# A graph network on one core: chunk one-hots by scalar_tensor_tensor, low one-hots on ScalarE, and a shorter ring

**Profiler page.** One profiled execution on the slowest core, in us unless ns is written; L12 is line 12 of the kernel. 1 busy time (PEld: TensorE's weight loads), 2 busy tenths in 40 slices (PEclk: granted clock), 3 DMA queues, 4 the chain that ended last, 5 costly groups with the idle time before them and its releaser, 6 DMA issues.

```text
span 3119.2 us, 48029 instructions
## 1 busy us (share of the span) xinstructions
PE 2541.5 (81%) x16231; PEld 2221.3 (71%) x16231; DVE 2148.1 (69%) x4255; ACT 948.7 (30%) x1116; POOL 1623.3 (52%) x1631
## 2 busy tenths in 40 slices
PE   4677878877787877787777778777999999999995
PEld 4666767776676777676666767665788888888884
DVE  8767767677766767677776767777798854454446
ACT  1112222222222222222212222225555554455441
POOL 7777777777777777777777777762000000000000
PEclk9777777777767777867777777878999999999997
DMA  6344444444444444444444444433233333423333
GB/s 218 111 119 123 125 126 124 125 123 127 124 119 126 123 127 123 126 123 123 123 124 126 123 124 124 125 110 103 106 132 151 142 121 121 162 102 147 136 142 83
DMA packets 145435, 394.67 MB, mean 127 GB/s; under 512 B 36829, under 2 KB 100153, under 8 KB 139817
## 3 DMA queue, kind: packets, MB, share of 16 engines
q1 hardware_dynamic: 93356, 278.06, 24.8%
q0 software_dynamic: 50176, 102.50, 14.6%
q10 hardware_dynamic: 1662, 10.97, 0.9%
HBM read 286.59 MB, written 104.80 MB: 125 GB/s over the span
## 4 chain that ended last, share of the span: by engine, by line
POOL 51%; PE 29%; issue 16%; DVE 2%; ACT 1%; DMA 1%; DVEq 0%; SPq 0%; ACTq 0%
POOL work L671 50%; PE psE L966 13%; PE psA L966 13%; PE psA L937 1%; ACT wide L776 0%; PE psA L906 0%; DVE z L1206 0%; PE psE L894 0%; PE psA L894 0%; DVE stats L1196 0%; DMA idx<-in_src_slots 0%; DMA work<-in_x_flat,idx 0%; ACT z L743 0%; PE psA L860 0%; PE psA L985 0%
## 5 line engine op out<-in xcount | busy, mean ns | idle before, releaser
L671 POOL DMA_INDIRECT work<-in_x_flat,idx x1568 | 1595.0, 1017 | 485.6 <-issue 477.1
L832 PE MATMUL psE<-we,work 65*128 65x128 f32 x3136 | 594.9, 368 | 469.1 <-DVE work L1094 406.8
L832 PEld LDWEIGHTS psE<-we,work 65*128 65x128 f32 x3136 | 548.9, 271 | 489.2 <-DMA work<-in_edge_cols 382.6
L1094 DVE TENSOR_TENSOR work<-psE,work 128x1024 f32<-128x1024 f32 x196 | 239.9, 1224 | 554.9 <-DMA work<-in_x_flat,idx 554.1
L860 PE MATMUL psA<-z 128*128 128x245 bf16 x3136 | 581.0, 354 | 0.0
L1114 DVE TENSOR_SCALAR z<-iota_c,key,scale 128x490 bf16<-128x490 f16 x1568 | 554.5, 414 | 21.6 <-DVE z L1106 0.9
L717 ACT ACTIVATE work<-psA 128x490 int32 x392 | 226.9, 579 | 899.3 <-PE psA L860 887.0
L966 PE MATMUL psE<-wide,halves 128*128 128x500 f32 (+1 forms) x2058 | 447.4, 375 | 5.7 <-ACT halves L785 5.3
L846 PEld LDWEIGHTS psS<-onehot,work 128*128 128x128 f32 x3136 | 416.1, 214 | 40.2 <-issue 34.4
L846 PE MATMUL psS<-onehot,work 128*128 128x72 f32 x3136 | 419.2, 292 | 22.2 <-DVE acc L1126 22.1
L704 ACT ACTIVATE work<-work 128x1024 f32<-128x1024 f32 x196 | 207.2, 1057 | 736.7 <-DVE work L1094 736.7
(11 more groups left out here) (160 smaller groups left out, 1299.3 us busy)
## 6 DMA issues: line engine op xcount, KB each, us to landing
counts<-adjacency SPq DMA_DIRECT2D x36, 3062.5 KB, 9.8
adjacency<-work SPq DMA_DIRECT2D x392, 245.0 KB
work<-in_edge_cols SPq DMA_DIRECT2D x196, 256.0 KB
work<-in_x_flat,idx POOLq DMA_INDIRECT x1568
counts<-adjacency SPq DMA_DIRECT2D x3, 1592.5 KB, 6.2
acc<-in_x_cols ACTq DMA_DIRECT2D x1, 3136.0 KB, 23.1
xn<-in_x_rows ACTq DMA_DIRECT2D x1, 3136.0 KB, 32.4
x_spill<-xn SPq DMA_DIRECT2D x12, 256.0 KB, 2.3
```

Source lines behind the costliest of these rows:

```text
L671: gp.indirect_dma_start(gath[0:size(g), g % R, j, :], None, x_flat[:, :], bass.IndirectOffsetOnAxis(ap=idx[0:size(g), g, j:j + 1], axis=0) ...
L832: mm = pe.matmul(psE0[0:n, j, :], eaT[0:FE + 1, g % RE, j, 0:n], we[:, :], start=True, stop=True)
L1094: ve.tensor_tensor(gath[0:n, g % R, :, :], psE0[0:n, :, :], gath[0:n, g % R, :, :], ALU.add).then_inc(sum_ok, 1)
```

**Starting point.**

| quantity | value |
|---|---|
| time, median of 3 runs | 3133.21 us (3130.27 to 3134.54) |
| time of the profiled execution | 3121.01 us |
| span of the profiled execution | 3119.2 us |
| GpSimd busy | 1623.3 us, 52% |
| TensorE matmul busy | 2541.5 us, 81% |
| VectorE busy | 2148.1 us, 69% |
| ScalarE busy | 948.7 us, 30% |
| first and last gather | 10.2 us, 2087.4 us |
| chain of waits, share of GpSimd, PE, issue | 51%, 29%, 16% |

**Task.**

```python
edge_index = jnp.stack([src, dst])
# layer 0: gather x[src], add the edge product, relu, sum by dst, MLP
m = jax.nn.relu(edge_feats @ W_e + b_e + node_feats[src])
agg = jax.ops.segment_sum(m, dst, num_segments=n)
z = (agg + (1.0 + eps) * node_feats) @ W1 + b1
...
x = _layernorm(x + z @ W2 + b2)
# layer 1: three GCN layers, h = relu(D^-1/2 (A + I) D^-1/2 (h @ W) + b)
x = _layernorm(x + gcn(x, edge_index))
```

**Patch.** The chunk one-hot is made by scalar_tensor_tensor, with the scale as a broadcast tensor operand, where it was tensor_scalar with two scalars. The low one-hot moves from VectorE to ScalarE, as relu(1 - |low - i|): eight Abs instructions of 128 elements and one Relu of 1024, two steps ahead. Its column of keys becomes float32. The ring of chunk one-hots shrinks from 32 to 24 entries (three steps), and the copied banks ("taken") move into the space set free. TensorE waits for the low one-hots itself, and ScalarE waits for the last take-apart ahead of the MLP.

```diff
-RB = 32
+RB = 24
-        low2 = sb("low2", [P, CH], F16)
-        work = sb("work", [P, 9574])
+        low2 = sb("low2", [P, CH])
+        work = sb("work", [P, 7614])
...
-        taken_at = full_at + SLOTS * 2 * HC
-        taken = work[:, taken_at:taken_at + TAKEN * 2 * HC].bitcast(I32).rearrange("p (s n) -> p s n", s=TAKEN)
+        taken_at = RB * HC + LB * J * P // 2
+        taken = zf[:, taken_at:taken_at + TAKEN * 2 * HC].bitcast(I32).rearrange("p (s n) -> p s n", s=TAKEN)
...
+            def low_hots(s):
+                if s >= LB:
+                    act.wait_ge(chunk_mm, HQ * (s - LB + 1))
+                for q in range(J):
+                    ins = act.activation(lows[:, s % LB, q, :], iota_c[:, 0:P], ACT.Abs, bias=low2[:, J * s + q:J * s + q + 1], scale=-1.0)
+                ins.then_inc(off_ok, 1)
+                act.wait_ge(off_ok, s + 1)
+                act.activation(lows[:, s % LB, :, :], lows[:, s % LB, :, :], ACT.Relu, bias=1.0, scale=-1.0).then_inc(low_ok, 1)
+
+            act.wait_ge(lows_in, 1)
+            for s in range(2):
+                low_hots(s)
             act.wait_ge(tab_in, 48)
             for s in range(G):
...
-                for i in range(HQ):
-                    evacuate(HQ * s + i, at[i])
+                evacuate(HQ * s, at[0])
+                if s + 2 < G:
+                    low_hots(s + 2)
+                evacuate(HQ * s + 1, at[1])
...
+            act.wait_ge(apart_ok, HQ * G)
...
             def chunk_pair(p, even_at, odd_at, clear_at):
+                if p % HP == 0:
+                    pe.wait_ge(low_ok, p // HP + 1)
                 pe.wait_ge(chunk_ok, 2 * p + 2)
...
-            def low_hots(s):
-                if s >= LB:
-                    ve.wait_ge(chunk_mm, HQ * (s - LB + 1))
-                ve.tensor_tensor(lows[:, s % LB, :, :], low2[:, J * s:J * s + J].unsqueeze(2).to_broadcast([P, J, P]),
-                                 iota_c[:, 0:P].unsqueeze(1).to_broadcast([P, J, P]), ALU.is_equal).then_inc(low_ok, 1)
-
             def chunk_hot(k):
                 if k >= RB:
                     ve.wait_ge(chunk_mm, (k - RB) // 4 + 1)
-                if k % J == 0:
-                    ve.wait_ge(low_ok, k // J + 1)
-                ve.tensor_scalar(hot[:, k % RB, :], iota_c[:, :], key[:, k:k + 1], scale[:, k:k + 1], ALU.is_equal, ALU.mult).then_inc(chunk_ok, 1)
+                ve.scalar_tensor_tensor(hot[:, k % RB, :], iota_c[:, :], key[:, k:k + 1], scale[:, k:k + 1].to_broadcast([P, 2 * HC]),
+                                        ALU.is_equal, ALU.mult).then_inc(chunk_ok, 1)
...
-            low_hots(0)
...
-                    low_hots(s + 1)
```

More of the change, by code:

```diff
@@ L182, in build @@
         full = work[:, full_at:full_at + SLOTS * 2 * HC].bitcast(U16).rearrange("p (s b h n) -> p s b h n", s=SLOTS, b=2, h=2)
-        taken_at = full_at + SLOTS * 2 * HC
-        taken = work[:, taken_at:taken_at + TAKEN * 2 * HC].bitcast(I32).rearrange("p (s n) -> p s n", s=TAKEN)
+        taken_at = RB * HC + LB * J * P // 2
+        taken = zf[:, taken_at:taken_at + TAKEN * 2 * HC].bitcast(I32).rearrange("p (s n) -> p s n", s=TAKEN)
         taken_low = taken.bitcast(U16).rearrange("p s (b n two) -> p s b n two", b=2, two=2)[:, :, :, :, 0]
-        assert taken_at + TAKEN * 2 * HC <= 9574 and RB * HC + LB * J * P // 2 <= 10112
+        assert full_at + SLOTS * 2 * HC <= 7614 and taken_at + TAKEN * 2 * HC <= 10112
         wide_at = dead_at
@@ L225, in build @@
         low_ok = sem("low_ok")
+        lows_in = sem("lows_in")
+        off_ok = sem("off_ok")
         rel_ok = sem("rel_ok")
@@ L1059, in _ @@
             link(ve.tensor_scalar(raw_hi, src_c, 0, P - 1, ALU.logical_shift_right, ALU.bitwise_and))
-            link(ve.tensor_copy(low2[:, :], raw_hi))
+            ve.tensor_copy(low2[:, :], raw_hi).then_inc(lows_in, 1)
             ve.wait_ge(slots_in, 16)
```

**Forecast.** GpSimd's 1568 gathers were taken to set the pace, with 0.5 us of excess a step, about 100 us over 196 steps. About half going, 0.25 us x 196 = 50 us, gave 3083 us, range 3040 to 3128.

**After the run.** The edit cost 0.62% of the run time.

The kernel became slower: 3149.13 us median of 10 runs (3145.03 to 3154.1), against 3129.88 us of the kernel before (3123.36 to 3134.54). The ratio is 1.0062, with a 95% interval of 1.0052 to 1.0072. The profiled execution has a span of 3144.0 us, 24.8 us more than before; the medians differ by 19 us.

What follows compares the result with a forecast made beforehand.

Steps and rivals of the forecast that it cites:

- GpSimd sets the pace, and a step has about 0.5 us of waits in it: Gathers on GpSimd: a step of eight takes 10.47 us against 9.9 undisturbed, an excess of about 100 us over 196 steps.
- As scalar_tensor_tensor I expect the slow rate, and no blocking of GpSimd: Chunk one-hots on VectorE: 0.58 us each instead of 0.354, no longer holding up the gathers.
- Half of the excess would go, 50 us: Gathers: take-apart instructions keep blocking, so about half the excess goes, 0.25 us x 196 steps = 50 us.
- The low one-hots leave VectorE: Low one-hots move to ScalarE, taking 1.22 us a step off VectorE's 7.5 us.
- scalar_tensor_tensor at 0.58 us, scaled from the low one-hot by elements: Chunk one-hot on VectorE: 1.217 x 490/1024 = 0.58 us, bringing VectorE to 8.1 of 10.2 us a step.
- ScalarE, the ring of 24 and the new waits cost nothing: ScalarE gains 5.8 us on 2.2 a step, below the step; the ring leaves two steps before reuse, so nothing waits there.
- The way to end slower that I named: VectorE: scalar_tensor_tensor takes about 0.9 us, needing 10.7 us a step plus waits for rows; kernel about 3190 us; slower 0.11.

**Why the prediction was wrong.**

The forecast was 3083 us, 50 us faster (range 3040 to 3128 us). The measured outcome, 19 us slower, comes from the chunk one-hot's new form: after the change the 740 steady gathers that started inside it took a mean of 1.050 us, while before the 417 inside the old form took 0.954 us. The 1568 gathers, one after another on GpSimd, set the pace; they were busy for 24.2 us more (1595.0 to 1619.2 us) and the profiled span is 24.8 us longer. The excess below is the gathers' time above the 0.94 us of an undisturbed one, in the steady part of the trace (100 to 2080 us). With tensor_scalar put back for the chunk one-hots and nothing else, the changed kernel took 3113.1 us, less than the 3134.2 us before on the same chip. With a chunk one-hot as long as the new one (715 against 720 ns) but streaming one tensor, it took 3061.8 us (3134.2 before), and the 754 steady gathers that started inside such an instruction took a mean of 0.943 us; with scalar_tensor_tensor it was the 1.050 us.

Point by point:

- **GpSimd sets the pace, and a step has about 0.5 us of waits in it: right.** In every kernel here the change in the gathers' summed duration is that in the span, within 3 us: +24.2 and +24.8 us after the change, -61.5 and -58.8 us with the long one-tensor instruction.
- **"As scalar_tensor_tensor I expect the slow rate, and no blocking of GpSimd": this step failed.** The slow rate came (0.660 us busy for 490 elements, where tensor_scalar had 0.354), the rest did not. I took the blocking to come from fast instructions alone, the chunk one-hots and the take-apart. The trace of before already told against it: 143 steady gathers started inside the low one-hot, at a slow rate (1.217 us for 1024 elements) with two tensors from SBUF, and took a mean of 1.225 us, while the 417 inside the fast chunk one-hot took 0.954 us. The addition of the rows, also slow (1.224 us for 1024) and with two tensors but one of them in PSUM, delayed none (185 gathers, 0.944 us). The window one-hot, with two tensors from SBUF, was like the low one-hot (31 gathers, 1.238 us). Among these slow instructions of the trace of before, the place of the operands told the ones that delayed gathers from the one that did not; why it should was not tested. The fast take-apart, with one tensor, does delay gathers (350, 1.061 us), as I had it.
- **Half of the excess would go, 50 us: wrong in sign.** In the steady part the excess over 0.94 us went from 106 to 132 us: 41 us left with the low one-hots, 81 us came with the chunk one-hots, which had cost 6, the take-apart fell from 42 to 31 us, and one gather behind a single long addition of a bias went from 6 to 9 us.
- **The low one-hots leave VectorE: right, but I gave their waits no term of their own.** They held 41 us of the excess. The change without the new chunk one-hot gains 21 us by the times (3134.2 to 3113.1). Its trace, against that of before (9 us below its median), has a span only 9 us shorter, 7 of them in the gathers, and an excess of 104 instead of 106 us: the excess rose in the window one-hots (9 to 33 us) and in the chunk one-hots (6 to 20 us).
- **scalar_tensor_tensor at 0.58 us, scaled from the low one-hot by elements: too small.** It is 0.720 us long and 0.660 us busy, 1.35 ns an element, where the low one-hot had 1.19 (1217 ns for 1024). "One per cycle" in the forecast stands for that 1.19 ns; the traces give times, not cycles. VectorE needs 8.5 us a step where I had 8.1. That alone did not make the kernel slow: with the long one-tensor instruction it needs 8.6 us a step in the fastest kernel of all.
- **ScalarE, the ring of 24 and the new waits cost nothing: held, as far as the trace shows.** They were not undone one by one. ScalarE is busy for 5.5 us of 10.6 a step, and GpSimd's idle time before the gathers stayed at 486 us. The page of the profile does put 34 gathers' idle time down to TensorE, 10.4 us in all, but each is the 0.30 us that stands behind a gather anyway.
- **The way to end slower that I named, a VectorE filled to 10.7 us a step by instructions of 0.9 us, was not the one that came.** It was busy for 8.5 of 10.6 us. The kernel ended slower by a path to which I had given nothing.

The two parts of the change are not independent. With the low one-hots on VectorE, scalar_tensor_tensor costs 170 us (3134.2 to 3304.5); with them on ScalarE it costs about 36 us (3113.1 to 3149.1, from two sets of runs in which the kernel before took 3134.2 and 3129.9). On VectorE the low one-hots stand right behind the take-apart, and there 50 gathers were held through all three instructions, 1.73 us each, 87 us in all.

**What to carry to other kernels.**

Where GpSimd issues gathers and sets the pace, count for each VectorE instruction how many of its tensors it reads from SBUF, not only how fast it runs. Here a per-partition scalar given as a broadcast tensor made a second one, and a form that hardly delayed gathers (0.954 us on average, 6 us of excess) became the main source of their delays (1.050 us, 81 us); with one tensor and the same length the gathers took 0.943 us. Before pricing such a change, sort the gathers of the old trace by the VectorE instruction in flight at their start: in the trace of before that put 41 of the 106 us of excess on the low one-hots and 42 on the take-apart.

**What the runs showed of the hardware that I had not expected.**

- A gather started inside a 0.71 us VectorE instruction with one SBUF tensor and an accumulator is not delayed at all (754 gathers, mean 0.943 us); inside a 0.72 us one with two it takes 1.050 us on average (740 gathers).
- Inside the new chunk one-hot the delay was longer when more of the instruction was left: after the change, 76 gathers for which the scalar_tensor_tensor had 0.46 to 0.56 us to run when they started were 0.36 us late on average, and 137 with 0.21 to 0.22 us were 0.09 us late. The 342 that started less than 0.1 us ahead of one were only 0.035 us late, where the instruction takes 0.72 us.
- A gather can be held past the instruction that it met. With scalar_tensor_tensor and the low one-hots both on VectorE, 50 gathers of 2.67 us ended 0.82 us after the third instruction of a gapless row of three. After the change, one gather of 9.62 us ended 0.82 us after a long addition and the four chunk one-hots behind it. Also after the change, 140 steady gathers that started just ahead of the addition of the window (one operand in PSUM), behind a chunk one-hot, were 0.20 us late; with the long one-tensor chunk one-hot ahead of it, 42 such gathers were not late at all.
- The fast tensor_scalar instructions differ. In the kernel before, those of the take-apart (two per bank, 0.40 us and up, 16-bit input with a stride) delay the 350 gathers that start in them by 0.12 us on average, those of the chunk one-hots the 417 by 0.014 us. Whether that lies in the access or in when they run was not tested; in the kernel with tensor_scalar put back the chunk one-hots' mean delay was 0.05 us, so the moment has a part in it.
